# A transformer layer: the last batch's closing stages by token tile, more zero matmuls in the ramp, and new instruction orders

## What was changed

The last batch's stages from the copy of its second half of values on (`o_copy`) are done one token tile at a time, in PSUM banks that differ by tile, and its output is stored in two DMAs. Zero matmuls are added at the start, between the first `scores` calls and up to the values of batch 0, and cut at the end; `keep_busy` now writes a bank that it is given and uses 64 rows of zeros in place of 128. All five engines' listed orders are changed: `rope_sum` and `low_parts` of batches 4 to 7 on POOL, first statistics earlier on DVE, `move_maxima` and the stores at other places in the DMA queue, and the interleaving of `scores`, `scores_t`, `values` and the projections on PE. The diff, cut to its core (the reordering of PE, ACT and DVE in the middle of the kernel is left out):

```diff
+        LAST = B - 1
+        TAIL_BANKS = dict(attn=(a1_ps, scoret_ps[0]), project=(score_ps[1], scoret_ps[1]), xn2=(a0_ps, pv_ps), ffn=(a1_ps, scoret_ps[0]))
...
+            def store_tile(t):
+                wait(sp, y_made, LAST + 2 + t)
+                sp.dma_start(out[LAST, t * P:(t + 1) * P], xs[:, LAST, t]).then_inc(y_out, 16)
...
             move_high(0, 1)
+            move_low(0, 0)
             move_low(0, 1)
-            move_low(0, 0)
             move_high(1, 0)
             move_high(1, 1)
...
             move_low(2, 1)
+            move_maxima(1)
             move_high(3, 0)
+            move_high(3, 1)
+            move_low(3, 1)
             move_low(3, 0)
-            move_high(3, 1)
-            move_maxima(1)
-            move_low(3, 1)
+            move_maxima(2)
...
+            store(2)
             move_high(7, 0)
-            store(2)
+            move_low(7, 0)
             move_high(7, 1)
-            move_low(7, 0)
             move_low(7, 1)
+            store(3)
...
+            store_tile(0)
+            store_tile(1)
+            sp.wait_ge(y_out, 16 * (B + T - 1))
...
+            def add_bias_tile(t):
+
+                wait(pool, x2_made, LAST + t + 1)
+                wait(pool, y_made, LAST + 1)
+                nc.gpsimd.tensor_tensor(x2_bias[:, t], x2[:, t], linear_bias[:, 1], ALU.add).then_inc(x2_bias_made, 1)
+
+            def deviation_tile(t):
+
+                wait(pool, var2_made, LAST + t + 1)
+                wait(pool, xn2_made, LAST)
+                nc.gpsimd.tensor_scalar(rstd2[:, 0, t:t + 1], mean_var2[:, t, 1:2], 1.0, EPS, ALU.mult,
+                                        ALU.add).then_inc(rstd2_step, 1)
+                wait(pool, rstd2_step, LAST + t + 1)
+                nc.gpsimd.tensor_tensor(rstd2[:, 1, t:t + 1], rstd2[:, 0, t:t + 1], minus_half[:, t:t + 1],
+                                        ALU.pow).then_inc(rstd2_made, 1)
+                wait(pool, rstd2_made, LAST + t + 1)
+                nc.gpsimd.tensor_scalar(shift2[:, t:t + 1], mean_var2[:, t, 0:1], rstd2[:, 1, t:t + 1], -1.0, ALU.mult,
+                                        ALU.mult).then_inc(shift2_made, 1)
...
-            rope_sum(4, pool, 1)
             causal(1, 4)
             add_bias(1)
+            deviation2(0)
             causal(1, 5)
-            deviation2(0)
+            rope_sum(4, pool, 1)
             low_parts(4, pool, 0)
...
+            rope_sum(7, pool, 0)
+            causal(4, 3)
+            low_parts(7, pool, 0)
+            causal(4, 4)
             rope_sum(7, pool, 1)
-            causal(4, 3)
-            rope_sum(7, pool, 0)
-            causal(4, 4)
-            low_parts(7, pool, 0)
...
-            add_bias2(7)
-            deviation2(7)
+            add_bias_tile(0)
+            deviation_tile(0)
+            deviation_tile(1)
+            add_bias_tile(1)
...
+            def o_copy_tile(t):
+
+                wait(act, pv_done, G * LAST + 4)
+                nc.scalar.copy(o_t[:, 1, :].rearrange("p (g s) -> p g s", g=2)[:, :, t * P:(t + 1) * P],
+                               pv_ps[:].rearrange("p (g s) -> p g s", g=2)[:, :, t * P:(t + 1) * P]).then_inc(o_made[1], 1)
+
+            def attn_t_copy_tile(t):
+                wait(act, attnt_ps, LAST + t + 1)
+                nc.scalar.copy(attn_t[:, :, t * P:(t + 1) * P],
+                               TAIL_BANKS["attn"][t][:, 0:D].rearrange("p (c s) -> p c s", c=C)).then_inc(attnt_made, 1)
+
+            def second_normalise_tile(t):
+                wait(act, shift2_made, LAST + t + 1)
+                nc.scalar.activation(xn2[:, t], x2[:, t], ACT.Identity, bias=shift2[:, t:t + 1],
+                                     scale=rstd2[:, 1, t:t + 1]).then_inc(xn2_made, 1)
+
+            def xn2_t_copy_tile(t):
+                wait(act, xn2t_ps, LAST + t + 1)
+                wait(act, ffn_ps, LAST)
+                nc.scalar.copy(xn2_h[:, :, t * P:(t + 1) * P],
+                               TAIL_BANKS["xn2"][t][:, 0:D].rearrange("p (c s) -> p c s", c=C)).then_inc(xn2h_made, 1)
...
-            o_copy(7, 1)
             second_normalise(6)
+            o_copy_tile(0)
+            o_copy_tile(1)
             xn2_t_copy(6)
-            attn_t_copy(7)
-            second_normalise(7)
-            xn2_t_copy(7)
+            attn_t_copy_tile(0)
+            attn_t_copy_tile(1)
+            second_normalise_tile(0)
+            second_normalise_tile(1)
+            xn2_t_copy_tile(0)
+            xn2_t_copy_tile(1)
...
+            def residual_tile(t):
+                wait(dve, proj_ps, LAST + t + 1)
+                wait(dve, x_bias_made, LAST + 1)
+                wait(dve, x2_bias_made, LAST)
+                wait(dve, xn2_made, LAST)
+                nc.vector.tensor_tensor(x2[:, t], TAIL_BANKS["project"][t][:, 0:D], x_bias[:, t], ALU.add).then_inc(x2_made, 1)
+
+            def statistics_tile(t):
+                wait(dve, x2_made, LAST + t + 1)
+                wait(dve, shift2_made, LAST)
+                nc.vector.bn_stats(stats2[:, t], x2[:, t]).then_inc(stats2_step, 1)
+                wait(dve, stats2_step, T * LAST + t + 1)
+                nc.vector.bn_aggr(mean_var2[:, t], stats2[:, t]).then_inc(var2_made, 1)
+
+            def xn2_low_tile(t):
+
+                wait(dve, xn2h_made, LAST + t + 1)
+                wait(dve, ffn_ps, LAST)
+                nc.vector.tensor_tensor(xn2_l[:, :, t * P:(t + 1) * P],
+                                        TAIL_BANKS["xn2"][t][:, 0:D].rearrange("p (c s) -> p c s", c=C),
+                                        xn2_h[:, :, t * P:(t + 1) * P].bitcast(F32), ALU.subtract).then_inc(xn2l_made, 1)
+
+            def output_tile(t):
+
+                wait(dve, ffn_ps, LAST + t + 1)
+                wait(dve, x2_bias_made, LAST + t + 1)
+                nc.vector.scalar_tensor_tensor(xs[:, LAST, t], TAIL_BANKS["ffn"][t][:, 0:D], wf_scale[:, 0:1], x2_bias[:, t],
+                                               ALU.mult, ALU.add).then_inc(y_made, 1)
+
             first_statistics(0)
             low_weights(0)
...
-            residual(7)
-            second_statistics(7)
-            xn2_low(7)
-            output(7)
+            residual_tile(0)
+            statistics_tile(0)
+            residual_tile(1)
+            statistics_tile(1)
+            xn2_low_tile(0)
+            xn2_low_tile(1)
+            output_tile(0)
+            output_tile(1)
...
-            def keep_busy(count):
-
+            def keep_busy(count, dst):
+
+
+
+                if dst is c_ps:
+                    pe.wait_ge(y_made, 1)
                 for _ in range(count):
-                    mm(scoret_ps[0][:], zeros_bf[:, 0:P], zeros_bf[:], start=True, stop=True)
+                    mm(dst[:], zeros_bf[0:ROWS, 0:P], zeros_bf[0:ROWS, :], start=True, stop=True)
...
+            def o_transpose_tile(t, *after):
+                if after:
+                    wait(pe, *after)
+                wait(pe, o_made[0], LAST + 1)
+                wait(pe, o_made[1], LAST + t + 1)
+                if t == 1:
+                    wait(pe, o_made[1], LAST + T)
+                for g in range(G):
+                    last = nc.tensor.transpose(ot_banks[t][:, g * P:(g + 1) * P],
+                                               o_t[:, g // 2, (g % 2) * S + t * P:(g % 2) * S + (t + 1) * P], ident)
+                last.then_inc(ot_ps, 1)
+
+            def tile_transposed(dst, src, t, sig):
+                for c in range(C):
+                    last = nc.tensor.transpose(dst[:, c * P:(c + 1) * P], src[:, t, c * P:(c + 1) * P], ident)
+                last.then_inc(sig, 1)
+
+            def attn_transpose_tile(t):
+                wait(pe, attn_made, T * LAST + t + 1)
+                tile_transposed(TAIL_BANKS["attn"][t], attn[:].rearrange("p t h d -> p t (h d)"), t, attnt_ps)
+
+            def attn_project_tile(t):
+                wait(pe, attnt_made, LAST + t + 1)
+                wait(pe, y_made, LAST + 1)
+                for c in range(C):
+                    last = mm(TAIL_BANKS["project"][t][:, 0:D], attn_t[:, c, t * P:(t + 1) * P], wo[:, c, :], start=c == 0,
+                              stop=c == C - 1)
+                last.then_inc(proj_ps, 1)
+
+            def xn2_transpose_tile(t):
+                wait(pe, xn2_made, LAST + t + 1)
+                tile_transposed(TAIL_BANKS["xn2"][t], xn2, t, xn2t_ps)
+
+            def ternary_linear_tile(t):
+                wait(pe, xn2h_made, LAST + t + 1)
+                wait(pe, xn2l_made, LAST + t + 1)
+                for c in range(C):
+                    for xpart in (xn2_h, xn2_l):
+                        last = mm(TAIL_BANKS["ffn"][t][:, 0:D], xpart[:, c, t * P:(t + 1) * P], wf_t[:, c, :],
+                                  start=c == 0 and xpart is xn2_h, stop=c == C - 1 and xpart is xn2_l)
+                last.then_inc(ffn_ps, 1)
+
             pe.wait_ge(zeros_made, 1)
-            busy_start(8)
+            busy_start(22)
```

(140 more changed lines are left out.)

246 lines of the change are left out of this document (119 added, 127 removed).

## What the kernel has to compute

```python
def _layernorm(x, axis=-1, eps=1e-05):
    m = jnp.mean(x, axis=axis, keepdims=True)
    v = jnp.var(x, axis=axis, keepdims=True)
    return (x - m) / jnp.sqrt(v + eps)

# attention of x: (8, 256, 256), 16 heads of 16 channels
qkv = x @ w_qkv + b_qkv
qkv = qkv.reshape(B, S, H, 3 * hd).transpose(0, 2, 1, 3)
q, k, v = jnp.split(qkv, 3, axis=-1)
q = q * cos + rotate_half(q) * sin
k = k * cos + rotate_half(k) * sin
logits = jnp.einsum('bhqd,bhkd->bhqk', q, k) / math.sqrt(hd)
logits = jnp.where(causal, logits, jnp.float32(-9000000000000000.0))
score = jax.nn.softmax(logits, axis=-1)
attn = jnp.einsum('bhqk,bhkd->bhqd', score, v)
attn = attn.transpose(0, 2, 1, 3).reshape(B, S, D)
return attn @ w_o + b_o

# feed forward: one linear with weights of -1, 0 and 1 times a scale
scale = jnp.mean(jnp.abs(weight))
w_t = jnp.clip(jnp.round(weight / (scale + EPS)), -1.0, 1.0)
w_ste = weight + jax.lax.stop_gradient(w_t * scale - weight)
return jnp.einsum('bsi,oi->bso', x, w_ste) + bias

# the layer
x = x + attention(_layernorm(x))
x = x + ffn(_layernorm(x))
```

## Where the time went without the edit

| | |
|---|---|
| median of 3 runs | 217.67 us (216.44 to 219.4) |
| the profiled execution | 217.96 us, its span 216.2 us |
| PE busy | 180.4 us (83%) |
| DVE busy | 149.9 us (69%) |
| POOL busy | 125.0 us (58%) |
| ACT busy | 108.7 us (50%) |
| mean granted TensorE clock | 0.929 of full speed |

### One profiled run, no edit

The page is one execution under the profiler, slowest core; times in us unless marked ns, Lnnn a source line. Parts: engine busy times, 40 slices in busy tenths (PEclk is TensorE's granted clock), DMA queues, the critical chain, the costliest instruction groups (busy, mean ns, idle before and its releaser), DMA issues.

```text
span 216.2 us, 4858 instructions
## 1 busy us (share of the span) xinstructions
PE 180.4 (83%) x1868; PEld 140.4 (65%) x1868; DVE 149.9 (69%) x329; ACT 108.7 (50%) x205; POOL 125.0 (58%) x212
## 2 busy tenths in 40 slices
PE   6299689589784998899988999899969989887843
PEld 1267559369554886688857976777857766655513
DVE  1839877997886689869966996879957663533411
ACT  3442234134664348484678236666754877924030
POOL 1924974064794149974597269459935847953130
PEclk9769999856999599999999999999999999999985
DMA  6999796709549000741066114704901001010101
GB/s 221 337 321 203 171 181 144 149 9 207 86 105 193 7 0 0 183 120 50 6 162 132 52 19 126 157 9 128 212 8 58 0 2 55 3 49 0 49 0 52
DMA packets 20423, 21.42 MB, mean 99 GB/s; under 512 B 1584, under 2 KB 19120, under 8 KB 20400
## 3 DMA queue, kind: packets, MB, share of 16 engines
q1 hardware_dynamic: 20112, 20.32, 39.6%
q10 hardware_dynamic: 288, 0.79, 1.0%
HBM read 4.59 MB, written 2.10 MB: 31 GB/s over the span
## 4 chain that ended last, share of the span: by engine, by line
PE 41%; DVE 19%; ACT 11%; POOL 9%; DMA 9%; issue 7%; SPq 2%; POOLq 0%; ACTq 0%; DVEq 0%
PE a_ps L1133 8%; DVE neg_max L851 7%; PE scoret_ps L1198 6%; ACT probs L588 5%; PE pv_ps L1222 4%; DMA qk_rows<-max_t 4%; PE c_ps L1241 4%; PE c_ps L1267 3%; PE score_ps L1172 3%; DMA qk_rows<-parts 3%; POOL roped L265 3%; DVE rope_s L832 3%; DVE rope_c L831 2%; PE score_ps L1166 2%; DMA xs<-in_x 2%
## 5 line engine op out<-in xcount | busy, mean ns | idle before, releaser
L851 DVE TENSOR_REDUCE neg_max<-score_ps 128x2 f32<-128x512 f32 (+1 forms) x90 | 57.6, 682 | 13.8 <-PE score_ps L1172 13.6
L588 ACT ACTIVATE probs<-scoret_ps 128x512 f32<-128x512 f32 x90 | 49.0, 599 | 33.2 <-PE scoret_ps L1198 31.9
L402 POOL TENSOR_SCALAR_AFFINE_SELECT probs<-probs 128x256 f32<-128x256 f32 (+1 forms) x96 | 45.1, 491 | 31.3 <-ACT probs L588 30.2
L265 POOL TENSOR_TENSOR roped<-rope_c,rope_s 128x512 f32<-128x512 f32 x15 | 19.5, 1306 | 20.0 <-DVE rope_s L832 20.0
L1198 PE MATMUL scoret_ps<-qk_rows 64*128 64x256 f32 (+1 forms) x240 | 24.7, 306 | 6.4 <-DMA qk_rows<-max_t 3.4
L1222 PE MATMUL pv_ps<-probs,v 128*32 128x128 f32 (+1 forms) x512 | 24.5, 329 | 1.5 <-ACT o_t L628 0.8
L1172 PE MATMUL score_ps<-qk_rows 62*128 62x128 f32 (+1 forms) x240 | 25.6, 314 | 0.0
L1198 PEld LDWEIGHTS scoret_ps<-qk_rows 64*128 64x128 f32 x240 | 17.8, 195 | 12.0 <-ACT probs L588 5.1
L1133 PE MATMUL a_ps<-xn_h,wqk_h 128*128 128x256 f32 x64 | 20.9, 326 | 0.8 <-DVE xn_l L880 0.8
L831 DVE SCALAR_TENSOR_TENSOR rope_c<-a_ps,qk_bias,const 128x256 f32<-128x256 f32 x32 | 15.2, 476 | 8.2 <-PE a_ps L1133 8.1
L1222 PEld LDWEIGHTS pv_ps<-probs,v 128*32 128x32 f32 x512 | 14.6, 109 | 9.3 <-issue 1.5
(11 more groups left out here) (104 smaller groups left out, 381.4 us busy)
## 6 DMA issues: line engine op xcount, KB each, us to landing
qk_rows<-parts SPq DMA_DIRECT2D x48, 256.0 KB, 4.2
xs<-in_x SPq DMA_DIRECT2D x8, 256.0 KB, 6.3
out_y<-xs SPq DMA_DIRECT2D x8, 256.0 KB, 2.5
qk_rows<-spare_r SPq DMA_DIRECT2D x6, 256.0 KB, 8.5
wqkv<-in_w_qkv ACTq DMA_DIRECT2D x2, 384.0 KB, 4.0
spare<-in_rows SPq DMA_DIRECT2D x1, 512.0 KB, 6.0
const<-in_consts SPq DMA_DIRECT2D x1, 256.0 KB, 5.4
wo<-in_w_o SPq DMA_DIRECT2D x1, 256.0 KB, 6.3
```

The costliest lines, as they stand in the source:

```text
L265: eng.tensor_tensor(roped[:, s], rope_c[:, s], rope_s[:, s], ALU.add if s else ALU.subtract).then_inc(rope_made[s], 1)
L402: nc.gpsimd.affine_select(out=blk, in_=blk, compare_op=ALU.is_ge, fill=0.0, base=0, pattern=[[0, blk.shape[1]], [1, P]], channel_multiplie ...
L588: nc.scalar.activation(probs[n // 6][:, n % 6, :], exp_banks(b, m)[n % 2][:], ACT.Exp, scale=HD ** -0.5).then_inc(exp_done, 1)
L851: nc.vector.tensor_reduce(neg_max[a % 2][:, t, r, pairs.start:pairs.stop], max_banks(a, m)[r][:].rearrange("p (h k) -> p h k", k=keys), AX ...
```

## Measured

The kernel now needs 6.5% less time.

The changed kernel took 204.20 us (median of 4 executions, 201.71 to 204.72); the kernel before, run beside it, 218.53 us (216.44 to 220.09). The ratio is 0.9351, with a 95% interval of 0.9226 to 0.9477: faster by 6.5%. The ratios here and in the table of the runs leave out executions over 1.5% above the fastest of the same kernel, by which only two of the kernel before (its fastest, 212.39 and 214.27 us) remain beside the first four kernels of the experiments, so there the medians and the traces are the better measure. The profiled execution took 204.72 us, its span is 203.0 us, 13.2 us under the 216.2 us of before.

The account below looks back on a forecast made before the run. Bound by TensorE at a lowered clock in the ramp and one batch's engine-to-engine chain at the end; 2.2 + 1.6 + 1.5 + 1.0 + 2.5 - 1.0 = 7.8 us off 217.67 us, predicting 210.0 us (205.0 to 215.5 us).

Parts of the forecast that it names:

- the term for the middle: At 70 to 80 us, fills keep the clock up: 1.5 us; earlier maxima moves and mended rope order: 1.0 us.
- The head: At the start, zero matmuls ahead of the transposes bring full clock to zeros and transposes: 2.2 us off the path.
- The projection of 24 matmuls at 4.65 us: In the ramp, fills in the wait for the first maxima keep the clock up for this projection: 1.6 us.
- The zeros in the ramp: Fills keep the clock up for 1.6 us and 1.5 us, but may hold up real work by 1.0 us.
- The end: In the last batch's closing stages, tiles overlap, while GpSimd's three steps run twice and give back 1.5 us: 2.5 us net.
- The path to the other side: Middle bound by order among engines, ramp gain lost: only the tail's 2.5 us stay, 215.2 us; within 2% had chance 0.20.

## Afterwards

### Why the prediction was wrong

The prediction was 210.0 us with a range of 205.0 to 215.5 us; 204.20 us was measured, below the range. The direction was right, as was the side that had the chance of 0.75 (faster by over 2%), but 7.8 us were forecast and the medians differ by 14.3 us (by 12.5 us against the 216.65 and 216.70 us that the kernel before took beside the experiments).

**The main cause of the measured outcome** is two places. Between the end of batch 1's maxima and that of batch 2's 7.2 us were gained (20.5 to 13.3 us), above all as the DMA of batch 1's maxima now goes ahead of batch 3's large moves: this one line, moved alone in the kernel before, took 4.2 us out of the stretch (212.52 us in place of 216.65 us), and put back alone in the changed kernel it added 5.0 us (208.89 in place of 204.20 us). Then the closing stages brought 5.2 us in the traces; with the old ones put back alone the changed kernel took 208.18 us, 4.0 us more. The rest is small in sum: 0.4 us by the end of batch 1's maxima, and 0.4 us for batches 3 to 7 together (3.2 us lost up to batch 6's maxima, 3.5 us won in batch 7's, neither tested alone).

**The step that failed was the term for the middle.** The prediction saw that TensorE was never idle at a granted clock of 0.69 at 70 to 80 us, gave 1.5 us for that, to be won by the zero matmuls, and put the earlier move of the maxima together with the rope order at 1.0 us. These 2.5 us stand against 7.2 us measured. It did not ask what stood ahead of the dip. That was a wait of 2.85 us for the maxima's DMA, at 67 to 70 us, and the two are one event: with the wait gone the dip went too (clock 1.00 at 70 to 80 us). With the wait filled with 12 zero matmuls the dip went as well, and 2.4 us of the stretch with it in the trace, though the median of that kernel fell by 1.0 us only. In the trace of before the wait is TensorE's second longest single one. The granted clock is 0.50 or 1.00 in every record (1.2 or 2.4 GHz); it fell to 0.50 half a microsecond before the end of the 2.85 us wait and stayed there for 6.8 us, though TensorE was busy again. The Trainium skill, "TensorE: Matmul & The Clock Gate", Part 1, says that the throttled state is the default and that activity releases it; the traces agree.

The other 3.0 us of this stretch came with the new orders. The 36 zero matmuls added in the ramp are not their cause: without them the stretch is 13.3 us too. In part the work was only put off: VectorE's rope products of batch 4 now stand behind batch 2's last maxima and not between them, and 1.8 us was handed back by the end of batch 3's maxima (a lead of 5.8 us after 7.6 us). This share was not tested alone.

**The head: right in size, and given back.** At the start 2.2 us were forecast from zeros and transposes at full clock. By the first rope products 2.0 us were there (ten zeros in 2.26 us). Only 0.4 us was left at the end of batch 1's maxima. The six DMAs of batch 0's rows were issued from 20.8 us on in place of 22.8 us, but the last of them landed at 32.8 us, and before at 32.6 us: the DMA engines' busy share is 1.11 at 20 to 30 us, against 0.92 in the kernel before, and TensorE now waits 1.5 us for the rows. The prediction took every microsecond saved on TensorE as one on the path and did not ask what the next stage waits for.

**The projection of 24 matmuls at 4.65 us, 1.6 us forecast: missed in the profiled execution.** The clock fell at 43.8 us all the same, for 10.2 us, with seven of the added zero matmuls inside the dip; the 24 matmuls took 2.60 and 1.63 us, 0.4 us less than before. Whether the clock falls there is not fixed by the program: with the old closing stages, and the same instructions up to there, the profiled execution had no dip and was 3.3 us ahead.

**The zeros in the ramp: no saving of time is shown.** The prediction let them bring back the clock (1.6 and 1.5 us) and took 1.0 us off for work that they hold up, 2.1 us net. Without the 36 in the ramp the changed kernel took 206.27 us, 2.1 us more. That the figures agree is luck. The kernel before alone moved by 1.9 us between the two measurements, and in the traces the kernel without these zeros was 2.4 us late before the first of them was due and took 0.8 us less from there to the end of batch 1's maxima, with 17.1 us at half clock there against 10.2 us. They do raise the mean clock: it was 0.949 to 0.963 without them and 0.975 to 0.988 with them.

**The end: 2.5 us forecast, 5.2 us measured.** The part that was reckoned, the overlap of the two tiles less what GpSimd gives back, came out nearly right: 2.7 us from the end of batch 6's output to the end of batch 7's. GpSimd's three steps run from 194.99 to 197.48 us, 2.5 us for the two tiles in place of 1.6 us (205.93 to 207.51): 0.9 us given back in place of 1.5 us, as the power step takes 0.56 us for one tile and 0.70 us for two, and not 0.70 us for either. What was left out was outside the tiles: 1.3 us as, by the lists, batch 6's second norm and its low part go ahead of batch 7's work (not tested alone), 0.4 us in the store, and 0.8 us as the last linear no longer runs at half speed (8 matmuls in 2.06 us before; 4 and 4 in 0.70 and 0.67 us after). This last share is not a merit of the tiles: with the old stages put back the last linear ran at full speed as well (1.19 us).

**The path to the other side**, that time won in the ramp is lost again in new waits while the clock still falls, was half true: it is what became of the head, but not of the middle.

### What to carry to other kernels

When a stretch runs at half clock, look at the wait just ahead of it and at what ended it: the price of that wait is the wait and part of the slow stretch behind it (here 2.85 us of waiting and 6.8 us at half clock cost 4.2 us together). In one DMA queue put the small transfer that somebody waits for ahead of the large ones that are needed a batch later. A saving early on counts only when the next stage's other inputs come earlier as well, and a new order on one engine can cost time unless the lists of the engines that it feeds are changed with it: batch 7's rope and move order, tried on top of the one moved DMA line but without the new order of ScalarE, gave 214.98 us in place of 212.52 us.

### What the runs showed of the hardware

- Large moves issued on one queue landed one after the other: batch 3's four landed at 64.7, 65.9, 67.4 and 68.5 us, and the small maxima's transfer issued behind them at 65.1 us landed at 69.9 us, 4.8 us later. With none of them ahead, the last of it was issued at 65.5 us and TensorE ran on it at 67.8 us. The Trainium skill, "DMA: Bandwidth & Descriptors", section on queues, rings and completion order, says that on each DMA engine the descriptors are consumed in ring order; the landings here, one after the other in the order of issue, agree.
- The same program is not at the same clock in each execution. Thirteen executions of the kernel before ran from 212.39 us at a mean clock of 0.975 to 219.30 us at 0.928. At a mean clock of 0.975 the changed kernel took 203.82 and 204.72 us: 8 us less than before at the same clock. So some of the 14.3 us between the medians goes with less half-speed time, and some 8 us are there at an equal clock (against a single execution of the kernel before). The Trainium skill, "TensorE: Matmul & The Clock Gate", Part 1, says that the number of slow matmuls at the start of one kernel varies from run to run. The mean clocks here vary too, and the traces show falls in the middle of a kernel that come in one execution and not in another.
- A wait of TensorE for the DMA of batch 0's rows was followed by a fall of the clock where it was long: with waits of 3.54 and 3.64 us, ending at 34.94 and 35.39 us, the clock fell at 36.30 and 36.35 us; with waits of 1.50 and 1.77 us at the same place it did not. The length of the wait is not of the edits, as the programs are the same up to there: the last of its six DMAs landed at 34.8 and 35.3 us in the one case and at 32.8 and 33.0 us in the other.
- Back-to-back work ahead of a dip did not always prevent it: in the changed kernel 11 zero matmuls ran up to 42.3 us, one more after, then TensorE sat idle for 1.14 us, and the clock fell at 43.8 us. With the same instructions and an idle stretch of 1.04 us it did not fall in the run with the old closing stages. What decides between the two is left open.
